# Later places for the weighing of gathered rows, in thirds, and a later division of the attention output

## The chip, the cores and the metric

The kernel runs on one core of one Trainium2 chip. The metric is the device time of one execution in microseconds, the median of a few runs. The engines are called PE (TensorE), ACT (ScalarE), DVE (VectorE), POOL (GpSimd) and SP (SyncE). Each works through its own list of instructions in the order in which the program wrote it, and waits on semaphores that the others raise.

## What is computed

A patch embedding and a first attention-like layer make 64 x 132 = 8448 tokens of 64 channels. Then comes the layer in which nearly all the time lies: for each of 8 heads, every token picks 16 of 4096 table rows by a product-key search, and its key and value are the mean of those rows, weighted by a softmax over the 16 scores. Causal attention runs over these keys and values. Cut to that layer:

```
q  = (x @ Wq) / 8                                # 8 heads of 64
kv_scores, indices = product_key_top16(x)        # softmax weights and 16 of 64*64 rows for each head
k  = sum(kv_scores * keys_table[indices])        # per token and head
v  = sum(kv_scores * values_table[indices])
out = softmax(causal(q @ k.T)) @ v
h  = h + out @ Wo
```

## The kernel before

The program has a front part (patches and the first layer), a main part and a final part (the output projection). The change lies in the main part alone. Its order is written out by hand for each engine, all engines running through the same numbered slots.

Tokens go in 22 blocks of 384, three tiles of 128 each (numbered by t). A block takes 160 slots; the hardware loop holds two blocks and runs 11 times. Five of the eight heads are "dense": for each of 32 chunks of the table (one chunk a slot) PE builds scores (L948, L952), ACT takes their exponent into wt (L1080), and PE multiplies wt with the table chunk (L923). DVE supplies the masks for it, drop (L1294), one for four slots, in each slot that divides by four and eight slots ahead of PE's use. PE in slot c needs wt of slot c-2, and its scores the freed bank of slot c-3.

Three heads, g0, g1 and g2, are "gathered": DVE lists the 16 row numbers of every token (row_of, L1256), POOL fetches them with 16 indirect DMAs for each tile (L809), one for each of the 16 picks, and the rows are summed by their shares. That makes 9 tiles with 144 gathers in a block; below they are called tile 0 to tile 8. There are three buffers rows[t], so POOL may start a tile only when the third tile before it has been weighed, and a head only when its row_of is known. In the slot WEIGH[n] and those behind it, tile n is summed: ACT multiplies picks 0 to 3 with their shares in slots W+1 and W+2 (L1050, it waits there for the landing of all 16 gathers), DVE then adds picks 4 to 15 in twelve scalar_tensor_tensor instructions (L1279) in slots W and W+1, which wait for ACT's second half, PE sums and turns the four partial sums in slot W+8 (L918), ACT copies the result out in slot W+9 (L1059), and SP stores it in slot WEIGH of the head's last tile + 11.

Beside this run, in phases of 20 slots, the selection of another head (function select, stages 0 to 19, begun 57 slots ahead of the block, so that stage 0 of a phase lies in a slot that is 3 modulo 20) and the attention of a head of an earlier block (function attend, stage = slot modulo 20). The row numbers come in stage 17 of a gathered head, on DVE in slot 140 (g0, for the next block), 20 (g1) and 80 (g2). In a dense head's selection DVE makes the distances near (stages 12 to 14, L1183), folds them (stages 15 to 18, L1191, L1199, L1202) into rank (L1205), which PE needs five slots later (L848); in between, stage 11 (L1178) waits for an exponent that ACT makes in a slot three further on, and stage 14 for a logarithm that ACT makes two slots further on. In attend, ACT makes the reciprocal sums inv_sums (L1042) in slot 19 of the phase, and DVE divides with them (oT, L1313) in its slot 16, so DVE must lag by three slots there. SP stores oT in slot 19, and PE's slot 4 of the next phase waits for oT.

On DVE the order within a slot is: mask, attend, select, weigh.

Of the kernel before, what the change touches and what calls it, by code (L numbers as in the profile page):

```python
# [21 lines left out]
GROUP = 4  # L22
# [7 lines left out]
PHASES = (("d", 0), ("g", 0), ("d", 1), ("g", 1), ("d", 2), ("d", 3), ("g", 2), ("d", 4))  # L30
ATTENDS = (("d", 3, 1), ("g", 2, 1), ("d", 4, 1), ("d", 0, 0), ("d", 1, 0), ("g", 0, 0), ("d", 2, 0), ("g", 1, 0))
LEAD = 57
WEIGH = (6, 23, 39, 54, 71, 86, 108, 123, 136)
COMMON = (("top", 6), ("cut", 6), ("top2", 6), ("cand", 1), ("idx2", 1), ("best", 3))
AFTER = (("cand1", 3), ("best2", 3), ("cand2", 3), ("picked", 1))
STAGES = {"d": COMMON + AFTER + (("place", 1), ("key", 1), ("near", 3), ("shift", 1), ("near8", 3), ("near4", 1), ("near2", 1)),
# [456 lines left out]
def main(nc, ctx, sb, sem, bank, env):  # L493
# [11 lines left out]
    with ExitStack() as local:  # L505
# [593 lines left out]
        def _(dve):  # L1099
# [168 lines left out]
                    after_step("g_inv")  # L1268
                    nc.vector.tensor_tensor(share[j][:], weight[:].bitcast(f32), g_inv[:].unsqueeze(2).broadcast_to([128, TILES, TOP]), ALU.mult)

            def weigh(i, g, t, half):
                j = g % NG
                if half == 0:
                    dve.wait_ge(s["scaled"], i * (6 * NG) + (3 * g + t + 1))
                for r in ((4,), (8, 12))[half]:
                    for y in range(4):
                        if r > 4 and y % 2 == 0:
                            dve.wait_ge(s["summed"], 8 * (3 * g + t) + r - 8 + y + 2)
                        last = nc.vector.scalar_tensor_tensor(out=part[t][:, y, :], in0=rows[t][:, r + y, :], scalar=share[j][:, t, r + y:r + y + 1],  # L1279
                                                              in1=part[t][:, y, :], op0=ALU.mult, op1=ALU.add)  # L1280
                        if r < 12:
                            last.then_inc(s["summed"], 1)
                if half == 1:
                    last.then_inc(s["weighed"], 1)

            def mask(i, e, m):
# [10 lines left out]
            def attend(i, m, sub):  # L1297
                n = i * (2 * HEADS) + m
                if sub == 4:
                    dve.wait_ge(s_sim[0], n + 1)  # L1300
                    nc.vector.tensor_reduce(negmax[:, 0:2, :].rearrange("p b k -> p (b k)"),
                                            Bk[0:HALF, 0:396].rearrange("p (k t) -> p k t", t=HALF), AX.X, ALU.max, negate=True)
                if sub == 6:
                    dve.wait_ge(s_sim[1], n + 1)
                    nc.vector.tensor_reduce(negmax[:, 2, :], Ck[0:HALF, 0:198].rearrange("p (k t) -> p k t", t=HALF), AX.X, ALU.max,
                                            negate=True).then_inc(s["negmax2"], 1)
                if sub == 7:
                    dve.wait_ge(s["negmax2"], n + 1)
                    nc.vector.tensor_tensor(negmax[:, :, 1], negmax[:, :, 1], negmax[:, :, 2], ALU.min).then_inc(s["negmax"], 1)  # L1309
                if sub == 16:  # L1310
                    dve.wait_ge(s["inv_sums"], n + 1)
                    dve.wait_ge(d_o, i * (32 * HEADS) + 16 * (m + 1))
                    nc.vector.tensor_tensor(oT[:], Ck[0:C, 0:ATT], inv_sums[:], ALU.mult).then_inc(s["o_sb"], 1)  # L1313
# [17 lines left out]
            with dve.Fori(0, NBLK // 2) as i:  # L1331
                for q in range(2):
                    for slot in range(SLOTS):
                        d, c = slot // CHUNKS, slot % CHUNKS
                        e = q * ND + d
                        if c % GROUP == 0:
                            mask(i, e + (c // GROUP + 2) // GROUPS, (c // GROUP + 2) % GROUPS)
                        attend(i, q * HEADS + slot // PHASE, slot % PHASE)
                        select(i, *selecting(q, slot))
                        for y in range(2):  # L1340
                            if slot - y in WEIGH:
                                w = WEIGH.index(slot - y)
                                weigh(i, q * NG + w // 3, w % 3, y)

                dve.drain()
                dve.wait_ge(s["step"], step(2, 2, "near4"))
# [137 lines left out]
```

## Time and profile before

| | us |
|---|---|
| median of 3 runs | 6018.2 (6013.81 to 6024.13) |
| the profiled execution: its time | 6009.31 |
| its span, first to last instruction | 6007.6 |
| PE busy in it | 5134.1 (85%) |
| DVE busy | 4739.9 (79%) |
| POOL busy | 4018.8 (67%) |
| ACT busy | 3069.8 (51%) |

The main part's loop fills about 467 to 5811 us of the span; the rest is the front and the final part. "Busy" leaves out the time in which an engine only issues, branches or waits, so that an engine may be unable to go faster though it is busy for two thirds of the time. TensorE's granted clock has a mean of 0.914 of full speed over the span.

### The profile page before, as it was taken

The page shows a single profiled execution, that of the slowest core. Times are in us where ns is not written, and L with a number is a line of the kernel's source. Part 1 is how long each engine was busy: PE and PEld are TensorE (multiplying, and loading weights), DVE is VectorE, ACT ScalarE, POOL GpSimd, SP SyncE. Part 2 cuts the span into 40 slices and gives each one's busy share as a digit, 9 for nine tenths or more (in the row PEclk, how much of TensorE's full clock was granted, in tenths as well). Part 3 has the DMA queues.
Part 4 walks back from the last instruction along what each step waited for, and adds up shares of the span by engine and source line. Part 5 has one row for each costly group of instructions (what it writes and reads, how often), then busy time and mean ns, then how long its engine had stood idle before and what let it go on. Part 6 is the DMA issues. An engine that isn't in the chain of part 4 may idle for free. (4 is left out here: it accounts for less than half of the span.)

```text
span 6007.6 us, 112456 instructions
## 1 busy us (share of the span) xinstructions
PE 5134.1 (85%) x27121; PEld 3392.4 (56%) x27121; DVE 4739.9 (79%) x22539; ACT 3069.8 (51%) x7946; POOL 4018.8 (67%) x3206
## 2 busy tenths in 40 slices
PE   5547888898988988988899888898988889988978
PEld 3434555555555655555555555565555555555547
DVE  4568888888878987888788888887888878888860
ACT  2324555555555655555555555555555555555540
POOL 0007787787877877878778777787787877877830
PEclk7558999999999999999999999999999999999985
DMA  3015655555655656555555565555555655556534
GB/s 85 16 46 139 156 151 143 159 151 145 158 137 151 162 142 159 154 150 151 144 151 153 147 162 143 152 158 146 145 154 147 160 137 154 154 139 164 150 105 146
DMA packets 525578, 850.97 MB, mean 142 GB/s; under 512 B 218349, under 2 KB 400305, under 8 KB 510705
## 3 DMA queue, kind: packets, MB, share of 16 engines
q1 hardware_dynamic: 423537, 635.61, 39.8%
q0 software_dynamic: 101376, 207.82, 13.0%
q8 instruction: 255, 4.18, 0.3%
q14 instruction: 410, 3.36, 0.2%
HBM read 726.37 MB, written 79.00 MB: 134 GB/s over the span
## 5 line engine op out<-in xcount | busy, mean ns | idle before, releaser
L809 POOL DMA_INDIRECT rows<-tabg,row_of x3168 | 4005.5, 1264 | 1746.4 <-issue 1398.4
L923 PE MATMUL bank<-wt,tbl 128*128 128x384 f32 x7044 | 2938.3, 500 | 263.2 <-ACT wt L1080 262.3
L1080 ACT ACTIVATE wt<-bank 128x384 f32<-128x384 f32 x3520 | 1721.4, 490 | 1701.0 <-PE bank L952 1626.2
L923 PEld LDWEIGHTS bank<-wt,tbl 128*128 128x128 f32 x7044 | 1271.4, 195 | 527.2 <-ACT wt L1080 292.5
L948 PE MATMUL bank<-pairs,sel_score 128*128 128x384 f16 x3520 | 1171.0, 333 | 28.1 <-issue 22.4
L952 PE MATMUL bank<-drop,out 128*128 128x384 f16 x3520 | 1166.4, 331 | 5.6 <-DVE drop L1294 5.6
L1294 DVE TENSOR_TENSOR drop<-rep 128x1536 f16<-128x1536 f16 x882 | 831.9, 943 | 42.1 <-issue 30.8
L1279 DVE SCALAR_TENSOR_TENSOR part<-rows,share,part 128x128 f32<-128x128 f32 x2376 | 653.7, 340 | 50.1 <-ACT part L1050 49.3
L952 PEld LDWEIGHTS bank<-drop,out 128*128 128x128 f16 x3520 | 351.3, 100 | 491.9 <-issue 470.2
L948 PEld LDWEIGHTS bank<-pairs,sel_score 128*128 128x128 f16 x3520 | 362.2, 103 | 317.9 <-issue 58.9
L1313 DVE TENSOR_TENSOR oT<-bank,inv_sums 64x396 f32<-64x396 f32 x179 | 100.5, 561 | 557.5 <-ACT inv_sums L1042 554.2
L1050 ACT ACTIVATE part<-rows,share 128x128 f32<-128x128 f32 x792 | 272.9, 396 | 440.4 <-DMA rows<-tabg,row_of 440.1
L1183 DVE TENSOR_TENSOR near<-key_of,key 128x2048 uint16<-128x2048 uint16 x336 | 399.1, 1213 | 0.0
L1029 ACT ACTIVATE prob<-bank,negmax 66x66 f32<-66x66 f32 (+1 forms) x1074 | 307.3, 344 | 154.3 <-DVE negmax L1309 153.7
L918 PEld LDWEIGHTS bank<-ident,part 128*128 128x128 f32 x1584 | 208.6, 201 | 149.8 <-issue 132.0
L918 PE MATMUL bank<-ident,part 128*128 128x128 f32 x1584 | 229.2, 290 | 67.1 <-DVE part L1279 65.4
L904 PE MATMUL bank<-pT,v_s 66*128 66x132 f32 x1074 | 248.8, 315 | 10.0 <-issue 7.5
L888 PE MATMUL bank<-kT,qT 128*66 128x66 f32 (+1 forms) x2148 | 254.2, 256 | 0.0
L888 PEld LDWEIGHTS bank<-kT,qT 128*66 128x66 f32 x2148 | 202.9, 144 | 54.6 <-issue 48.7
L1116 DVE FIND_INDEX8 idx<-val,S 128x8 uint32<-128x64 f32 x1074 | 229.3, 214 | 0.0
L904 PEld LDWEIGHTS bank<-pT,v_s 66*128 66x128 f32 x1074 | 188.8, 207 | 70.8 <-issue 29.7
L1117 DVE MATCH_REPLACE8 S<-val,S 128x64 f32<-128x64 f32 x1074 | 218.9, 204 | 0.0
(188 smaller groups left out, 6635.1 us busy)
## 6 DMA issues: line engine op xcount, KB each, us to landing
tbl<-in_table SPq DMA_DIRECT2D x448, 512.0 KB
rep<-rk_d SPq DMA_DIRECT2D x444, 384.0 KB
rows<-tabg,row_of POOLq DMA_INDIRECT x3168
pairs<-split SPq DMA_DIRECT2D x888, 48.0 KB
rep<-rk_d SPq DMA_DIRECT2D x444, 48.0 KB
kv_d<-kv_s SPq DMA_DIRECT2D x111, 192.0 KB
kT<-kv_d SPq DMA_DIRECT2D x180, 99.0 KB
ya<-yT_d SPq DMA_DIRECT2D x180, 99.0 KB
```

What stands on the lines that cost most here:

```text
L809: pool.indirect_dma_start(rows[t][:, r, :], None, tabg[x], bass.IndirectOffsetOnAxis(ap=row_of[x][:, t, r:r + 1], axis=0)).then_inc(d_rows ...
L888: last = nc.tensor.matmul(dst[0:HALF, lo:lo + wide], qT[:, b * T + a * HALF:b * T + a * HALF + HALF], kT[:, b * T:b * T + wide], start=Fal ...
L904: nc.tensor.matmul(Ck[:, b * T:(b + 1) * T], v_s[:, 2 * b, :], pT[:, b * 198:b * 198 + T], start=True, stop=False)
L918: last = nc.tensor.matmul(Gb, part[t][:, y, :], ident[:], start=(y == 0), stop=(y == 3))
L923: last = nc.tensor.matmul(kv_b[p][:, 0:BLK], tbl[p][:, c, :], wt[c % 4][:], start=(c == 0), stop=(c == CHUNKS - 1))
L948: nc.tensor.matmul(score_b[c % 3][:, 0:BLK], sel_score[:, c % 8, :], pairs[p][:, z // 2, z % 2, :], start=True, stop=False)
L952: nc.tensor.matmul(score_b[c % 3][:, 0:BLK], out16[:], drop[(c // GROUP) % RING][:, c % GROUP, :], start=False, stop=True).then_inc(s["sco ...
L1029: last = nc.scalar.activation(prob[:, b * 198 + lo:b * 198 + lo + wide], src[0:HALF, at + lo:at + lo + wide], ACT.Exp, bias=negmax[:, b, a ...
L1080: nc.scalar.activation(wt[c % 4][:], score_b[c % 3][:, 0:BLK], ACT.Exp).then_inc(s["probs"], 1)
L1183: nc.vector.tensor_tensor(near[:, t].rearrange("p (a k) r -> p a k r", a=2), key_of[:], key[:, t].unsqueeze(2).broadcast_to([128, 2, NK, T ...
L1279: last = nc.vector.scalar_tensor_tensor(out=part[t][:, y, :], in0=rows[t][:, r + y, :], scalar=share[j][:, t, r + y:r + y + 1], in1=part[t ...
L1294: nc.vector.tensor_tensor(drop[m % RING][:], rep0[p][:, g:g + GROUP, :], rep1[p][:, z % 2, :].unsqueeze(1).broadcast_to([128, GROUP, BLK]) ...
```

## The change

The nine slots in which gathered tiles are weighed move 2 to 11 slots later (by 2, 2, 3, 5, 6, 7, 4, 7 and 11). All that is counted from WEIGH moves with them: ACT's halves, PE's turning, ACT's copy and SP's store. The twelve DVE sums of a tile, four and eight in two slots before, are four, four and four in three slots. On DVE, in a slot that doesn't divide by four, the weighing now stands ahead of the selection's stage; in a slot with a mask it stays behind it. DVE's division of the attention output moves from slot 16 to slot 18 of its phase. PE's, ACT's, POOL's and SP's code is otherwise the same.

```
-WEIGH = (6, 23, 39, 54, 71, 86, 108, 123, 136)
+WEIGH = (8, 25, 42, 59, 77, 93, 112, 130, 147)
...
-            def weigh(i, g, t, half):
+            def weigh(i, g, t, third):
                 j = g % NG
-                if half == 0:
+                if third == 0:
                     dve.wait_ge(s["scaled"], i * (6 * NG) + (3 * g + t + 1))
-                for r in ((4,), (8, 12))[half]:
-                    for y in range(4):
-                        if r > 4 and y % 2 == 0:
-                            dve.wait_ge(s["summed"], 8 * (3 * g + t) + r - 8 + y + 2)
-                        last = nc.vector.scalar_tensor_tensor(out=part[t][:, y, :], in0=rows[t][:, r + y, :], scalar=share[j][:, t, r + y:r + y + 1],
-                                                              in1=part[t][:, y, :], op0=ALU.mult, op1=ALU.add)
-                        if r < 12:
-                            last.then_inc(s["summed"], 1)
-                if half == 1:
+                r = 4 * third + 4
+                for y in range(4):
+                    if third and y % 2 == 0:
+                        dve.wait_ge(s["summed"], 8 * (3 * g + t) + 4 * third - 4 + y + 2)
+                    last = nc.vector.scalar_tensor_tensor(out=part[t][:, y, :], in0=rows[t][:, r + y, :], scalar=share[j][:, t, r + y:r + y + 1],
+                                                          in1=part[t][:, y, :], op0=ALU.mult, op1=ALU.add)
+                    if third < 2:
+                        last.then_inc(s["summed"], 1)
+                if third == 2:
                     last.then_inc(s["weighed"], 1)
...
-                if sub == 16:
+                if sub == 18:
                     dve.wait_ge(s["inv_sums"], n + 1)
                     dve.wait_ge(d_o, i * (32 * HEADS) + 16 * (m + 1))
                     nc.vector.tensor_tensor(oT[:], Ck[0:C, 0:ATT], inv_sums[:], ALU.mult).then_inc(s["o_sb"], 1)
...
                         attend(i, q * HEADS + slot // PHASE, slot % PHASE)
-                        select(i, *selecting(q, slot))
-                        for y in range(2):
+                        if c % GROUP == 0:
+                            select(i, *selecting(q, slot))
+                        for y in range(3):
                             if slot - y in WEIGH:
                                 w = WEIGH.index(slot - y)
                                 weigh(i, q * NG + w // 3, w % 3, y)
+                        if c % GROUP:
+                            select(i, *selecting(q, slot))
```

## Rows read from the trace of the kernel before

**Rows 1.** Waits of all engines: engine, line, releaser: us in total, times, longest.

```profile
POOL rows L809 <- issue: 1398.4, 3147, 439.7
DVE oT L1313 <- ACT inv_sums L1042: 554.2, 167, 12.5
...
ACT part L1050 <- DMA rows<-tabg,row_of: 440.1, 99, 11.7
POOL rows L809 <- DVE row_of L1256: 348.0, 21, 18.3
...
PE bank L923 <- ACT wt L1080: 262.3, 56, 8.7
DVE total L1178 <- ACT top_exp L1006: 221.7, 29, 12.0
PE bank L848 <- DVE rank L1205: 207.0, 91, 15.8
...
PE bank L918 <- DVE part L1279: 65.4, 80, 1.2
```

**Rows 2.** Windows over two block cycles of POOL; columns: engine busy (instructions), clock, DMA.

```profile
core 0: us, PE busy (x) PEld busy (x) DVE busy (x) ACT busy (x) POOL busy (x), PEclk, DMA share, GB/s
2643.18:2868.85 225.67, 202.06 (x1069) 130.85 (x1066) 192.90 (x942) 124.19 (x327) 182.15 (x143) 0.97 0.59 156
2868.85:2885.41 16.56, 11.27 (x46) 6.99 (x47) 8.64 (x45) 6.91 (x17) 0.00 (x0) 0.69 0.16 47
2885.41:3111.50 226.09, 204.62 (x1081) 132.70 (x1079) 193.98 (x949) 125.72 (x331) 182.49 (x144) 0.97 0.60 157
...
2885.41:3127.50 242.09, 215.90 (x1126) 139.66 (x1125) 202.62 (x994) 132.50 (x348) 182.52 (x144) 0.95 0.57 151
```

**Rows 3.** Timeline of POOL at a block's end: start, us, instruction, idle before, releaser.

```profile
2866.59 0.94 POOL L809 DMA_INDIRECT rows<-tabg,row_of  x1 [0.30 <-issue]
2867.83 0.94 POOL L809 DMA_INDIRECT rows<-tabg,row_of  x1 [0.30 <-issue]
2885.42 0.94 POOL L809 DMA_INDIRECT rows<-tabg,row_of  x1 [16.64 <-DVE row_of L1256]
2886.67 1.38 POOL L809 DMA_INDIRECT rows<-tabg,row_of  x1 [0.31 <-issue]
```

**Rows 4.** Timeline of ACT in the same stretch, slots 137 to 139.

```profile
2873.02 0.69 ACT L1050 ACTIVATE part<-rows,share 128x128 f32<-128x128 f32 x2 [11.58 <-DMA rows<-tabg,row_of]
2873.62 0.47 ACT L1080 ACTIVATE wt<-bank 128x384 f32<-128x384 f32 x1
...
2875.98 0.53 ACT L1042 ACTIVATE inv_sums<-ln_sums 64x396 f32<-64x396 f32 x1
```

**Rows 5.** Timeline of DVE in the same stretch, from the division of slot 136 on.

```profile
2876.63 0.56 DVE L1313 TENSOR_TENSOR oT<-bank,inv_sums 64x396 f32<-64x396 f32 x1 [12.42 <-ACT inv_sums L1042]
2877.12 0.54 DVE L1238 TENSOR_TENSOR chosen<-packed,picked 128x384 f32<-128x384 f32 x1
2877.58 1.12 DVE L1279 SCALAR_TENSOR_TENSOR part<-rows,share,part 128x128 f32<-128x128 f32 x4
2878.63 0.84 DVE L1247 MAX8 sixteen<-chosen 128x8 f32<-128x64 f32 x6
2879.40 2.16 DVE L1279 SCALAR_TENSOR_TENSOR part<-rows,share,part 128x128 f32<-128x128 f32 x8
...
2884.28 0.18 DVE L1256 TENSOR_SCALAR row_of<-sixteen 128x48 uint32<-128x48 uint32 x1
```

**Rows 6.** Groups by line: count, busy us, mean ns, idle before and releasers.

```profile
L809 POOL DMA_INDIRECT rows<-tabg,row_of x3168 | 4005.5, 1264 | 1746.4 <-issue 1398.4 <-DVE row_of L1256 348.0
```

**Rows 7.** The tile rows: count, duration ns min/median/max, first and last start us.

```profile
L809 POOL DMA_INDIRECT rows<-tabg,row_of x3168: 939/947/3867, 465.9 to 5777.2; - x198
```

**Rows 8.** Timeline of PE: the first matmuls that wait for ACT in the same stretch.

```profile
2874.14 1.65 PE L923 MATMUL bank<-wt,tbl 128*128 128x384 f32 x2 [8.57 <-ACT wt L1080]
2875.58 1.53 PE L872 MATMUL bank<-ya,wqs 128*128 128x396 f32 x2
```

**Rows 9.** Timeline of DVE in a dense phase, from division (slot 96) to rank (slot 101).

```profile
3051.61 0.56 DVE L1313 TENSOR_TENSOR oT<-bank,inv_sums 64x396 f32<-64x396 f32 x1 [2.44 <-ACT inv_sums L1042]
3052.09 2.35 DVE L1183 TENSOR_TENSOR near<-key_of,key 128x2048 uint16<-128x2048 uint16 x2
3054.36 0.15 DVE L1187 TENSOR_TENSOR shift<-val,ln_total 128x3 f32<-128x3 f32 x1
...
3059.58 0.56 DVE L1205 TENSOR_TENSOR rank<-near 128x384 f16<-128x384 uint16 x1
```

**Rows 10.** Timeline of PE at slot 106, where it takes that rank.

```profile
3060.38 0.33 PE L848 MATMUL bank<-ident,rank 128*128 128x128 f16 x3 [1.31 <-DVE rank L1205]
```

**Rows 11.** Timeline of ACT at the end of the last block: tile 8's rows.

```profile
5783.54 0.69 ACT L1050 ACTIVATE part<-rows,share 128x128 f32<-128x128 f32 x2 [11.51 <-DMA rows<-tabg,row_of]
```

## The prediction

> **What bounds the kernel now.** I began with the shares of busy time, and they mislead: PE is busiest, and POOL, at 67%, looks idle a third of the time. The view of the waits corrects that [rows 1]: POOL's idle time is either "issue", 0.30 us behind every gather, or 348.0 us in 21 waits for row_of. It waits for nothing else, so POOL's list is a stream without slack, interrupted once in a block. The timeline of POOL shows the interruption [rows 3]: the last gather of a block begins at 2867.83 us, the next at 2885.42, after 16.64 us for row_of. The windows give the whole cycle [rows 2]: 225.67 us (one record short of 144 gathers) and 226.09 us of gathering, 16.56 us of waiting, 242.09 us in all; in that time DVE is busy for 202.62 us, PE for 215.90, ACT for 132.50. A cycle of POOL is thus the longest of the four even without its wait.
>
> Why row_of is late is read from the timelines of ACT and DVE in the same stretch. ACT in slot 137 waits 11.58 us for tile 8's rows, until 2873.02 us, 4.2 us after the end of the last gather [rows 3, 4]. Its inv_sums of slot 139 stand behind that wait; DVE sits in slot 136 for 12.42 us, for that inv_sums, at the division [rows 5]. Then DVE works through slots 136 to 140, tile 8's sums among it (1.12 + 2.16 us), and comes to row_of at 2884.28, 11.3 us after the landing. So the period is a loop: nine tiles gathered, tile 8 landed, ACT slot 137, DVE slot 136, row_of, nine tiles. PE's waits hang on it: 8.57 us at slot 140 in this block, and its matmuls are slower just after (two at L923 take 1.65 us) [rows 8], in a window whose mean clock is 0.69 against 0.97 [rows 2].
>
> **The change part by part.**
>
> *Weighing later.* Tile 8 goes from slot 136 to 147, so ACT's wait for its rows goes from slot 137 to 148, behind slot 139's inv_sums and, on DVE, behind row_of in slot 140. That cuts the loop. What remains ahead of row_of is tile 7's landing, at ACT's slot 131. From ACT's slot 137 to row_of it takes 11.3 us now; the six slots more are some 7 us (about 1.3 us a slot: 202 us of PE's work by 160), the sums of tile 8 (3.3 us) fall out, and the landing adds up to 4.2 us: about 19 us after tile 7's last gather. Tile 8's sixteen gathers take 25 us meanwhile (226.09 / 9). row_of is then known 6 us early, and POOL does not wait. For g2 (row_of in slot 80, nearest landing tile 4 in slot 78) and g1 (slot 20) the distance is larger. Removed: 21 waits, 348.0 us.
>
> The new places are 16 to 21 slots apart, and a tile takes 25 us, 17.8 slots of 160, so no tile is asked for long before it has landed. The buffers come free later, too: tile n + 3 needs tile n weighed, and that has the gathers of two tiles, 50 us, behind tile n's last gather, of which landing, ACT and DVE use some 15. I cost it at nothing; the cover is those 35 us. SP's store of a gathered head moves from slots 50, 97 and 147 to 53, 104 and 158, on its queue past a table load and a store of keys; its first reader, the load of attention's keys in slot 7 of the next phase, stands nine slots (12 us) behind the last of these. Nothing.
>
> *What POOL pays for running on.* A gather takes 947 ns in the median but 1264 in the mean [rows 6, 7]. The gathers beside an idle DVE are 0.94 us (two in [rows 3]), the one at 2886.67, beside a mask, 1.38. The stretch is (1264 - 947) x 144 = 45.6 us a block. While POOL waits, DVE does 8.64 us of work that stretches nothing today; while it gathers, DVE does 193 us [rows 2]. Priced alike, the 8.64 us add 45.6 x 8.64 / 193 = 2.0 us a block. Bounds: 0, if that work happens to be of the harmless kinds, and 8.64, if each of its microseconds holds a gather. I take 2.0, because it has the mix of today.
>
> The Trainium skill speaks against the change here: "SBUF — State Buffer", section "SBUF: two separate sides", says that a DMA issued from POOL cannot have its descriptors written while DVE runs certain wide operations, and waits for all of each. By that rule, taken at its full price, the wait removed would partly come back as longer gathers; this is a rival below.
>
> *Division in slot 18.* DVE's 554.2 us of waiting for inv_sums [rows 1] are partly the loop above, partly 2 to 3 us a phase, as the 2.44 us of [rows 9]. Two slots later, the near operations of slots 96 and 97 (2.35 + 0.15 us) stand ahead of the wait and fill it. From the division to the end of rank it is 3060.14 - 3051.61 = 8.5 us, and becomes 6.0; PE, which waits 1.31 us for that rank [rows 10], doesn't. Of the 207.0 us in which PE waits for rank (9.4 a block) I expect about 6 to go. What stays is at slot 66: tile 3's sums, in slots 59 to 61, now lie just ahead of the rank of slot 61 (4 us of them in the chain), where they lay in 54 and 55. The later oT has PE's slot 24 as its reader, six slots on; no cost.
>
> *Thirds, and one slot more.* A tile is finished in slot W + 2, where it was W + 1, and PE turns it in W + 8 as before. DVE's lag, 3 to 6 slots, uses most of that. PE waits 65.4 us there now, 3.0 a block; I allow up to 3 us more a block. Selection behind the weighing costs nothing by itself, since the same twelve sums and stages stand in the same slots. New pairs of neighbours on PE (turning in slot 50 just behind a split copy, in 138 behind a score copy) I price between 0 and 1 us each.
>
> *PE's own pace.* Is anything then slower than POOL? Of the 242.09 us, PE's waits for wt are 262.3 / 22 = 11.9, the low clock after them some 3, rank gives 6 back, turning takes 3 and the new pairs 1: 242.1 - 11.9 - 3 - 6 + 4 = 225. DVE has 203 us of work. POOL's 228 (225.7 + 0.3 + 2.0) lies above both, narrowly above PE's.
>
> **The sum**, against the profiled execution (6009.3 us):
> - 21 waits of row_of gone: -348.0, of which the usual 0.3 us each comes back: +6
> - stretch: 22 x 2.0 = +44
> - tail: the last gather begins at 5777.2 us [rows 7], tile 8's rows are used at 5783.54 [rows 11] in slot 137; 23 slots of the block follow now and 12 after the change. Eleven slots of 1.3 us, less what PE is late by: -11.
>
> Together -309: 5700 us. The median of the runs is 0.15% above the profiled one, so 5709; I say 5710. Bounds of this case: stretch 0, 5665; a wait of 2 us left in each cycle, 5755.
>
> **The rivals.**
>
> 1. *PE and DVE set the pace.* They lag each other by a fixed few slots, so that each local crowding is paid; my 225 leans on estimates of a few microseconds. If rank at slot 66, turning and ACT's waits for late tiles add 5 to 12 us, the period is 230 to 237: 5760 to 5910, typically 5820. For it: PE's and POOL's sums are 3 us apart. Against it: the wait for wt that goes is PE's largest.
>
> 2. *Longer gathers eat the gain.* At the full price of DVE's 8.64 us the stretch is 22 x 8.64 = 190 instead of 44: 5855. This is what the rule named above would give. Against it: the 193 us of DVE's work beside gathers cost only 45.6 today.
>
> 3. *row_of still gates POOL*, because tile 7's landing or DVE's crowded slots 130 to 140 make it late: with half the wait left, 8 us x 21 = 170 us more, 5880.
>
> 4. *Slower: DVE's lateness takes the place.* PE's slot W + 8 has one slot less for each of nine tiles, 9 x 1.3 = 11.7 us a block, the rank of slot 66 waits for 4 us of sums more, and ACT's waits for rows (440.1 us in 99 times now, mostly two tiles of a block) spread over all nine at 1 to 3 us instead of vanishing. On 227 us (242.1 less wt's and the clock's 15) that makes 252 at most: +10 x 22, 6240, typically 6100. It decides when DVE trails PE by more than six slots at each turning. Against it: DVE trails by less in a phase whose division doesn't wait.
>
> That the change does nothing would need row_of to hang on something else than ACT's slot 137; [rows 4, 5] leave little room.
>
> **How the numbers follow.** POOL's own pace 0.62 (5710); rival 1 0.17; rival 2 0.07; rival 3 0.05; rival 4 0.06; nothing 0.03. The range takes in the first case's bounds and rivals 1 and 2 down to their typical times: 5660 to 5860. A difference of 0.2% (12 us) is about what a measurement of this kernel can tell from none. Faster by more 0.91, within 0.2% 0.03, slower 0.06.
>
> **What would show it.** Right: POOL's waits for row_of nearly gone; a window of one cycle of 144 gathers near 228 us, with a mean gather near 1278 ns; ACT's waits for rows short and at other tiles; DVE's waits for inv_sums well under 300 us, PE's for rank under 120, at slot 66. Wrong: a POOL that waits for weighed buffers or row_of, a gather mean above 1300 ns, or PE waiting longer for rank and for DVE's sums than now.

## The result and the profile after

The changed kernel takes 5636.5 us in the median (5636.15 to 5636.56, 4 runs) against 6016.95 (6013.81 to 6024.13, 4 runs) for the kernel before: a ratio of 0.9366, 95% interval 0.935 to 0.9382. The gain is 380 us; 308 was forecast, and the time lies 24 us below the range. The profiled execution has a span of 5634.8 us, against 6007.6 before.

The waits of all engines in the kernel after (engine, line, releaser: us in total, times, longest), to be laid beside [rows 1]:

```profile
POOL rows L809 <- issue: 1399.5, 3168, 434.3
...
DVE part L1279 <- ACT part L1050: 333.0, 105, 9.4
ACT part L1050 <- DMA rows<-tabg,row_of: 214.3, 93, 4.8
...
PE bank L848 <- DVE rank L1205: 130.9, 76, 15.8
...
PE bank L923 <- ACT wt L1080: 100.2, 96, 3.2
...
PE bank L918 <- DVE part L1279: 80.8, 99, 1.6
DVE oT L1313 <- ACT inv_sums L1042: 70.6, 45, 6.9
```

POOL has no wait for row_of left; 348.0 us in 21 waits were the largest single thing to go. All 3168 gathers follow the one before by "issue" alone. PE's wait for wt (262.3 to 100.2) and DVE's for inv_sums (554.2 to 70.6) fell too; how much of the latter is the division's is told below. A wait that grew is DVE's for ACT's half of the sums, from 49.3 to 333.0 us. In the kernel before it was:

```profile
DVE part L1279 <- ACT part L1050: 49.3, 45, 4.5
```

POOL's timeline at the end of a block, beside [rows 3] (start, us, instruction, idle before and releaser): the next block begins without a pause.

```profile
2706.29 0.94 POOL L809 DMA_INDIRECT rows<-tabg,row_of  x1 [0.30 <-issue]
2707.53 1.30 POOL L809 DMA_INDIRECT rows<-tabg,row_of  x1 [0.30 <-issue]
2709.14 0.94 POOL L809 DMA_INDIRECT rows<-tabg,row_of  x1 [0.30 <-issue]
```

The windows over two cycles of POOL in the kernel after, beside [rows 2] (busy time of each engine, then clock and DMA):

```profile
core 0: us, PE busy (x) PEld busy (x) DVE busy (x) ACT busy (x) POOL busy (x), PEclk, DMA share, GB/s
2482.87:2707.54 224.67, 208.44 (x1112) 135.09 (x1110) 199.07 (x973) 130.22 (x344) 180.78 (x145) 0.98 0.62 162
2707.54:2932.62 225.08, 211.65 (x1142) 137.87 (x1141) 204.71 (x1016) 133.61 (x351) 181.20 (x145) 0.99 0.62 163
```

The group line of its gathers, beside [rows 6], and their row in the view of the tile, beside [rows 7]:

```profile
L809 POOL DMA_INDIRECT rows<-tabg,row_of x3168 | 3992.8, 1260 | 1399.5 <-issue 1399.5
```

```profile
L809 POOL DMA_INDIRECT rows<-tabg,row_of x3168: 940/947/6177, 460.6 to 5417.2; - x198
```

A cycle was 242.09 us and is 225: the 16.56 us of waiting are gone, and DVE's and PE's work of that stretch now runs beside gathers without making them longer on the whole (1264 to 1260 ns). The span divides at the first and the last gather: 460.6 us ahead of the first (5.3 less than before; over all the kernels, whose front part is the same, it is 460.6 to 467.4), 4956.6 between them (5311.3 before: 354.7 less), 217.6 from the start of the last to the end (230.4 before: 12.8 less). The three add up to the 372.8 us by which the profiled span fell.

### The profile page after: what moved, and what is told of

Same layout as the page of the kernel before. It is cut to its first block and busy times, and to the rows that moved or that the text cites. A ratio compares the mean times of both kernels' runs of the same rounds, so it can differ in the third digit from the quotient of the medians.

```text
span 5634.8 us, 112456 instructions
## 1 busy us (share of the span) xinstructions
PE 5009.7 (89%) x27121; PEld 3322.2 (59%) x27121; DVE 4724.5 (84%) x22539; ACT 3055.8 (54%) x7946; POOL 4006.1 (71%) x3206
## 5 line engine op out<-in xcount | busy, mean ns | idle before, releaser
L809 POOL DMA_INDIRECT rows<-tabg,row_of x3168 | 3992.8, 1260 | 1399.5 <-issue 1399.5
L923 PE MATMUL bank<-wt,tbl 128*128 128x384 f32 x7044 | 2883.9, 491 | 101.0 <-ACT wt L1080 100.2
L923 PEld LDWEIGHTS bank<-wt,tbl 128*128 128x128 f32 x7044 | 1244.1, 191 | 370.2 <-ACT wt L1080 143.4
L948 PE MATMUL bank<-pairs,sel_score 128*128 128x384 f16 x3520 | 1155.5, 328 | 18.0 <-issue 10.2
L952 PE MATMUL bank<-drop,out 128*128 128x384 f16 x3520 | 1152.4, 327 | 5.7 <-DVE drop L1294 5.7
L1279 DVE SCALAR_TENSOR_TENSOR part<-rows,share,part 128x128 f32<-128x128 f32 x2376 | 664.0, 342 | 333.0 <-ACT part L1050 333.0
L918 PE MATMUL bank<-ident,part 128*128 128x128 f32 x1584 | 224.3, 285 | 88.1 <-DVE part L1279 80.8
L904 PE MATMUL bank<-pT,v_s 66*128 66x132 f32 x1074 | 231.3, 297 | 1.6 <-ACT pT L1037 1.6
L1151 DVE MATCH_REPLACE8 cand<-best,cand 128x64 f32<-128x64 f32 x1074 | 212.5, 205 | 0.0
L897 PEld LDWEIGHTS bank<-ident,prob 66*66 66x66 f32 x1611 | 135.5, 115 | 129.7 <-issue 84.1
```

The costliest lines, as they stand in the source:

```text
L809: pool.indirect_dma_start(rows[t][:, r, :], None, tabg[x], bass.IndirectOffsetOnAxis(ap=row_of[x][:, t, r:r + 1], axis=0)).then_inc(d_rows ...
L918: last = nc.tensor.matmul(Gb, part[t][:, y, :], ident[:], start=(y == 0), stop=(y == 3))
L923: last = nc.tensor.matmul(kv_b[p][:, 0:BLK], tbl[p][:, c, :], wt[c % 4][:], start=(c == 0), stop=(c == CHUNKS - 1))
L948: nc.tensor.matmul(score_b[c % 3][:, 0:BLK], sel_score[:, c % 8, :], pairs[p][:, z // 2, z % 2, :], start=True, stop=False)
L952: nc.tensor.matmul(score_b[c % 3][:, 0:BLK], out16[:], drop[(c // GROUP) % RING][:, c % GROUP, :], start=False, stop=True).then_inc(s["sco ...
```

## The experiments

Theory 1 (the prediction's): the stream of POOL's gathers sets the time, and tile 8's place interrupted it. Theory 2: what stretches a gather is the length of DVE's runs of sums. Theory 3: it is which gather happens to meet which of DVE's instructions. Theory 4, formed after the first twelve runs: a held gather gets its turn at a gap between DVE's instructions, or when one comes that doesn't hold it.

### Tile 8 alone, and everything but tile 8

In the kernel before:

```
-WEIGH = (6, 23, 39, 54, 71, 86, 108, 123, 136)
+WEIGH = (6, 23, 39, 54, 71, 86, 108, 123, 147)
```

> The kernel before with one number changed: tile 8 is weighed from slot 147 instead of 136. Theory 1 (the stream of gathers is the bound, and only tile 8's place interrupts it): POOL's waits for row_of fall from 16.6 us a block to under 2 us, and the time to 5665 to 5710 us (6017 - 348 + 6 - 11, plus 0 to 44 us of longer gathers). Rival (the gain comes from DVE and PE: the later division, the thirds and the other eight places): the waits for row_of stay above 8 us a block and the time stays above 5850 us.

In the changed kernel:

```
-WEIGH = (8, 25, 42, 59, 77, 93, 112, 130, 147)
+WEIGH = (8, 25, 42, 59, 77, 93, 112, 130, 136)
```

> The changed kernel with tile 8 alone put back to slot 136. Theory 1: the loop closes again, POOL waits 10 to 17 us for row_of in each block, 5870 to 6020 us. Rival: the other parts carry the gain, and the time stays under 5750 us.

Measured: 5801.68 us (ratio 0.9645, 0.9625 to 0.9664) and 5945.98 us (0.9882, 0.9864 to 0.99). The group lines of the gathers, tile 8 alone and then all but tile 8:

```profile
L809 POOL DMA_INDIRECT rows<-tabg,row_of x3168 | 4063.9, 1283 | 1485.5 <-issue 1397.1 <-DVE row_of L1256 88.3
```

```profile
L809 POOL DMA_INDIRECT rows<-tabg,row_of x3168 | 4025.4, 1271 | 1671.7 <-issue 1397.3 <-DVE row_of L1256 274.3
```

Tile 8's place alone brings 217 of the 380 us; without it the other eight places, the thirds, DVE's order and the division bring 71. The rest comes only with both together. The waits for row_of follow tile 8: 348.0 before, 88.3 with it alone moved, 274.3 with it alone back. The second run is within what theory 1 expected; the first, at 4.0 us of waits a block, lies between the two forecasts (under 2, above 8) and meets neither. With tile 8 alone moved the mean gather does rise, 1264 to 1283 ns, 58 us in all. That is near the stretch of 44 us that was priced, but that it has that cause isn't shown: a pause on POOL that adds or moves no work on DVE shifts the gathers by 50 us (below).

### The thirds and the division undone

The changed kernel with four and eight sums in two slots again (weigh as it was, two slots), and with the division in its old slot:

```
-                        for y in range(3):
+                        for y in range(2):
```

> The changed kernel with the sums in two slots again (4 and 8), all else as changed. Theory 2 (a gather is held by a run of sums on DVE, and runs of eight hold it longer than runs of four, which is why the gathers did not lengthen): the mean gather rises from 1260 ns to 1285 to 1300 ns, and the time, at 144 x 22 gathers, by 80 to 125 us to 5715 to 5760 us. Rival (the work that DVE did while POOL waited is of kinds that hold no gather, so the thirds have no part in it): mean gather 1255 to 1265 ns, 5625 to 5650 us.

```
-                if sub == 18:
+                if sub == 16:
                     dve.wait_ge(s["inv_sums"], n + 1)
```

> The changed kernel with the division back in slot 16. Theory 1: DVE waits more for inv_sums (200 to 400 us instead of 71) and PE more for rank (180 to 250 us instead of 131), but both lie in the slack beside the stream of gathers: 5625 to 5660 us. Rival (DVE and PE set the pace): 2.5 us in each of 8 phases comes back, up to 20 us a block: 5750 to 6050 us.

Measured: 5692.25 us (0.9465, 0.9446 to 0.9484) with halves, 5632.71 us (0.9365, 0.9347 to 0.9383) with the division in slot 16. The group line of the gathers with halves:

```profile
L809 POOL DMA_INDIRECT rows<-tabg,row_of x3168 | 4044.0, 1277 | 1405.8 <-issue 1405.8
```

The waits with the division in slot 16:

```profile
DVE oT L1313 <- ACT inv_sums L1042: 384.2, 132, 8.4
...
PE bank L848 <- DVE rank L1205: 224.6, 110, 15.8
...
POOL rows L809 <- DVE row_of L1256: 44.0, 30, 8.4
```

The later division takes 314 us of DVE's waits for inv_sums and 94 us of PE's waits for rank away and is worth nothing (4 us, within the intervals). Theory 1's forecast is met in its numbers, but those waits don't lie wholly beside POOL's stream. Undone, the division makes POOL wait 44.0 us for row_of, and the gathers happen to be 49 us shorter (1245 ns), so that the two cancel. The thirds are worth 56 us, and nearly all of it is gathers: 1277 ns against 1260, 51 us. Both forecasts for halves are missed: theory 2 wanted 1285 ns and 5715 us at least, its rival 1265 and 5650 at most.

### Fewer gathers, and pauses between them

Eight gathers a tile, picks 8 to 15 using the rows of picks 0 to 7:

```
-                    for r in range(TOP):
+                    for r in range(TOP // 2):
...
-                    act.wait_ge(d_rows[t], i * (512 * NG) + 256 * (g + 1))
+                    act.wait_ge(d_rows[t], i * (256 * NG) + 128 * (g + 1))
...
-  in0=rows[t][:, r + y, :]
+  in0=rows[t][:, (r + y) % (TOP // 2), :]
```

> The changed kernel with 8 gathers a tile instead of 16; picks 8 to 15 are computed with the rows of picks 0 to 7, so the computation is the same in size and its output is another. It shows how fast PE, DVE and ACT go when the stream of gathers is out of the way. Theory 1 (the stream is what bounds the changed kernel): the time falls by more than 60 us, to 5300 to 5570 us (212 to 222 us a block). Rival (PE and DVE's own pace is the 225 us that the prediction estimated, and bounds the changed kernel just as much): 5600 to 5640 us.

All gathers, but POOL drained ahead of each block's first gather, or of each tile's:

```
             def gather(i, b, x):
+                if x == 0:
+                    pool.drain()
```

> The changed kernel with a drain of POOL ahead of each block's first gather: no work is added or moved on DVE, the stream of gathers only starts a little later against it. Theory 3 (which gather meets which run of DVE's work decides how long the gathers are, so that a shift alone changes their mean, either way): the mean gather moves by 5 ns or more from 1260 ns, and the time by 15 to 65 us from 5636, up or down. Rival (the stretch is a price for each kind of DVE work, whenever it comes): mean gather 1257 to 1263 ns, 5630 to 5650 us.

```
+                    pool.drain()
                     for r in range(TOP):
```

> The same drain ahead of each of the nine tiles' gathers. Theory 3: a different mean gather again, 5 ns or more from 1260, up or down. Rival: mean gather 1257 to 1263 ns; the drains alone cost 22 x 9 times their length, up to 60 us at 0.3 us each.

Measured: 5476.54 us (0.9115, 0.91 to 0.913), 5699.28 us (0.9471, 0.9455 to 0.9487) and 6541.12 us (1.0857, 1.0832 to 1.0882). The first is as theory 1 expected. With half the gathers POOL has slack, as its waits show, and the rest of the kernel runs at its own pace, 218 us a block (from one block's inv_sums on ACT to the next one's):

```profile
POOL rows L809 <- DVE row_of L1256: 2054.3, 65, 44.4
...
POOL rows L809 <- issue: 911.3, 1497, 437.7
...
POOL rows L809 <- DVE part L1279: 227.2, 22, 10.6
```

The pauses cost POOL 108.5 and 945.7 us (the idle time before the gathers, 1508.0 and 2345.2, against 1399.5; at most 60 was expected of the second), and the kernel 63 and 905. The gathers got 49.8 and 42.8 us shorter; with these taken off, a pause on POOL is paid about one for one, so POOL's stream is the bound of the changed kernel. One surprise is in the group lines: the same DVE work stretches the gathers less.

```profile
L811 POOL DMA_INDIRECT rows<-tabg,row_of x3168 | 3943.0, 1245 | 1508.0 <-issue 1508.0
```

```profile
L810 POOL DMA_INDIRECT rows<-tabg,row_of x3168 | 3950.0, 1247 | 2345.2 <-issue 2345.2
```

This is what theory 3 expected: a shift alone moves the mean.

### Other orders of the same DVE work

The changed kernel with all twelve sums of a tile in one run in slot W + 1; with select ahead of weigh in every slot; and with the sums one by one, each behind an instruction of the selection:

```
-                    for y in range(4):
+                for r in (4, 8, 12):
+                    for y in range(4):
```

> The changed kernel with all twelve sums of a tile in one run, in the second of its slots. Theory 2 (a run of sums holds a gather, and the longer the more): mean gather above 1285 ns (1260 with runs of four, 1277 with 4 and 8), time above 5715 us. Rival (the 56 us of the version with halves come from where the sums stand, not from the length of the run): 1260 to 1278 ns, 5630 to 5695 us.

```
-                        if c % GROUP == 0:
-                            select(i, *selecting(q, slot))
+                        select(i, *selecting(q, slot))
                         for y in range(3):
```

> The changed kernel with the selection's stage ahead of the weighing in every slot, as before the change. Both theories: the same sums in runs of four, DVE's order alone differs: 5620 to 5660 us, mean gather 1250 to 1270 ns. If the order were what shortens the gathers: above 5670 us.

```
+                def issue(*args, **kw):
+                    made = getattr(nc.vector, name)(*args, **kw)
+                    if queue:
+                        queue.pop(0)()       # one sum
+                    return made
```

> The changed kernel with the four sums of a slot put one by one behind the instructions of the selection's stage, so that there are hardly runs. Theory 2: mean gather 1215 to 1245 ns; at 3168 gathers 45 to 140 us less, 5500 to 5595 us, unless PE and DVE's own pace is met first. Rival (each sum holds a gather for its own length wherever it stands): mean gather 1255 to 1265 ns, 5625 to 5650 us.

Measured: 5736.13 us (0.9551, 0.9535 to 0.9567), 5762.7 us (0.9582, 0.9565 to 0.9599) and 5670.8 us (0.944, 0.9424 to 0.9455), with mean gathers of 1284, 1285 and 1261 ns. The group lines of the first two:

```profile
L809 POOL DMA_INDIRECT rows<-tabg,row_of x3168 | 4068.0, 1284 | 1406.0 <-issue 1406.0
```

```profile
L809 POOL DMA_INDIRECT rows<-tabg,row_of x3168 | 4071.4, 1285 | 1449.6 <-issue 1401.7 <-DVE row_of L1256 47.9
```

The run of twelve alone came out about as theory 2 wanted (above 1285 ns and 5715 us). The other two speak against it: runs of four with the selection ahead cost the same as runs of twelve, where both theories had expected 5620 to 5660 us, and hardly any runs give the mean of the changed kernel's runs of four (1261 ns against the 1215 to 1245 that theory 2 wanted). Without DVE's new order within the slot the changed kernel is 126 us slower: 78.6 of longer gathers and 47.9 of waits for row_of. Since a shift alone moves the gathers by 50 us, the 51 us of the thirds and the 78.6 of the order are what each is worth in this kernel, and not a price that would hold elsewhere.

### One run broken, and masks in halves

```
-WEIGH = (8, 25, 42, 59, 77, 93, 112, 130, 147)
+WEIGH = (8, 25, 42, 62, 77, 93, 112, 130, 147)
```

> The changed kernel with tile 3 weighed from slot 62 instead of 59, so that its sums stand behind the rank of slot 61 and not ahead of it. In the trace of the changed kernel the longest gather (6.17 us) meets the run of DVE's work there, and PE waits for that rank at slot 66. If the run is what holds it: no gather above 5.2 us in that place, 2 to 3.5 us a block less in gathers (mean 1236 to 1246 ns), PE's waits for rank under 100 us (131), 5555 to 5600 us. Rival (the scatter of alignment swallows it): mean gather 1250 to 1285 ns, 5610 to 5700 us, with less waiting for rank.

```
+                for x in (0, 2):
+                    last = nc.vector.tensor_tensor(drop[m % RING][:, x:x + 2, :], rep0[p][:, g + x:g + x + 2, :],
+                                                   rep1[p][:, z % 2, :].unsqueeze(1).broadcast_to([128, 2, BLK]), ALU.is_ge)
```

> The changed kernel with every mask made in two instructions of half the size. If a gather waits for the one instruction that runs when it comes: the 12 us a block that masks hold gathers for fall to about 7, mean gather 1215 to 1235 ns, 5500 to 5570 us, as far as PE and DVE's own pace (5477 us with half the gathers) allows. Rival (a gather waits until DVE's run of such instructions ends): mean gather 1250 to 1280 ns, 5620 to 5700 us.

Measured: 5592.01 us (0.9291, 0.9275 to 0.9306) and 5602.45 us (0.93, 0.9285 to 0.9316), mean gathers of 1243 and 1245 ns; the first is as expected if the run holds the gather, the second lies between its two forecasts and decides nothing. Both are faster than the changed kernel. What tile 3's sums did in slots 59 to 61 is read from the changed kernel's timelines, POOL and then DVE:

```profile
2818.89 6.17 POOL L809 DMA_INDIRECT rows<-tabg,row_of  x1 [0.30 <-issue]
2825.36 1.32 POOL L809 DMA_INDIRECT rows<-tabg,row_of  x1 [0.31 <-issue]
2826.99 0.94 POOL L809 DMA_INDIRECT rows<-tabg,row_of  x1 [0.30 <-issue]
```

```profile
2818.92 0.95 DVE L1199 TENSOR_TENSOR near<-near 128x1536 uint16<-128x1536 uint16 x1
2819.79 0.94 DVE L1294 TENSOR_TENSOR drop<-rep 128x1536 f16<-128x1536 f16 x1
2820.65 0.55 DVE L1202 TENSOR_TENSOR near<-near 128x768 uint16<-128x768 uint16 x1
2821.12 2.18 DVE L1279 SCALAR_TENSOR_TENSOR part<-rows,share,part 128x128 f32<-128x128 f32 x8
2823.23 0.54 DVE L1205 TENSOR_TENSOR rank<-near 128x384 f16<-128x384 uint16 x1
2823.70 0.54 DVE L1208 TENSOR_TENSOR sc_lo<-sc,sc_hi 128x384 f16<-128x384 f32 x1
2824.16 0.84 DVE L1112 MAX8 val<-S 128x8 f32<-128x64 f32 x6
2824.93 0.93 DVE L1294 TENSOR_TENSOR drop<-rep 128x1536 f16<-128x1536 f16 x1
2825.79 0.56 DVE L1301 TENSOR_REDUCE negmax<-bank 66x6 f32<-66x396 f32 x1
```

Each instruction here begins some 0.08 us before the one ahead ends. The gather that began at 2818.89 ends at 2825.06, 0.82 us behind the end of sc_lo (2824.24), after which a MAX8 follows; the next ends at 2826.68, 0.82 us behind the end of the mask (2825.86), after which a reduction follows. The first of the two was passed over at the ends of twelve instructions. In the changed kernel 1311 gathers took over 1.02 us, and each ended behind the end of a DVE instruction, by 0.82 us in the median (0.73 to 0.88 from the 1st to the 99th percentile). No held gather was passed over at a gap, that is where DVE's next instruction begins after the one ahead has ended. From this comes theory 4, and the next runs put it to the test.

### Gaps put in

Each of a slot's four sums waits for the one before to be complete; or the folds of near wait for each other, and the near work behind a mask waits for the mask:

```
-                    if third and y % 2 == 0:
-                        dve.wait_ge(s["summed"], 8 * (3 * g + t) + 4 * third - 4 + y + 2)
+                    if y:
+                        dve.wait_ge(s["summed"], 11 * (3 * g + t) + 4 * third + y)
+                    elif third:
+                        dve.wait_ge(s["summed"], 11 * (3 * g + t) + 4 * third)
...
-                    if third < 2:
+                    if third < 2 or y < 3:
                         last.then_inc(s["summed"], 1)
```

> The changed kernel in which each of a tile's four sums in a slot waits for the sum just ahead of it to be complete, so that DVE's instructions there stand a little apart (about 0.1 us) where they overlapped by 0.08 us. Theory 4 (a held gather gets its turn at any gap between DVE's instructions, and at the end of a run of instructions that follow each other at once; within a run it is mostly passed over): in the traces so far no gather was ever held across a gap. Then no gather is held across one here, the hold by the sums falls, the mean gather comes to about 1220 ns and the time to 5510 to 5580 us. Theory 3 alone (only which gather meets which instruction counts, gaps are indifferent): gathers are passed over at these gaps as often as before, the mean lies in the scatter of 1243 to 1285 ns, the time at 5590 to 5720 us. DVE pays some 0.1 us for each of 81 waits in a block, 8 to 10 us of its 205, which could show as later sums.

```
                     for t in range(TILES):
+                        if t:
+                            after_step("near8", t - 1)
...
                     after_step("near4")
+                    dve.wait_ge(s["dropped"], masks[0])      # stage 17; in stage 13 likewise
...
+                masks[0] = i * (2 * ND * GROUPS) + (e * GROUPS + m + 1)      # in mask
```

> The changed kernel with such waits in the dense heads' selection instead: the second and third fold of near (L1191) wait for the one before, and in the two stages that follow a mask directly with near work (stages 13 and 17) the first instruction waits for the mask to be complete. Some 20 waits a block, 2 to 3 us of DVE. Theory 4: the two longest runs are broken, the mean gather comes to about 1215 ns, the time to 5500 to 5570 us. Theory 3 alone: 1243 to 1285 ns, 5590 to 5720 us.

> Both kinds of waits on the kernel with tile 3 weighed in slot 62 (mean gather 1243 ns, 5592 us). Theory 4: about 1190 ns, which is 215 us a block for POOL; PE's own pace of 218 us a block, seen with half the gathers, then takes over, and the time is 5470 to 5540 us. Theory 3 alone: 5550 to 5680 us.

Measured: 5716.3 us (0.9502, 0.9482 to 0.9522), 5556.61 us (0.9234, 0.9215 to 0.9253) and 5739.68 us (0.9536, 0.9515 to 0.9557). The group lines of the gathers, in that order:

```profile
L809 POOL DMA_INDIRECT rows<-tabg,row_of x3168 | 3795.1, 1198 | 1671.2 <-issue 1387.8 <-DVE row_of L1256 281.6 <-DVE part L1281 1.8
```

```profile
L809 POOL DMA_INDIRECT rows<-tabg,row_of x3168 | 3723.1, 1175 | 1587.9 <-issue 1388.8 <-DVE row_of L1262 199.1
```

```profile
L809 POOL DMA_INDIRECT rows<-tabg,row_of x3168 | 3552.2, 1121 | 1935.5 <-issue 1389.5 <-DVE row_of L1262 543.0 <-DVE part L1287 3.0
```

All three means lie below the 1243 to 1285 ns of every kernel without the gaps, and further down than expected (1220, 1215, 1190): theory 4 holds, theory 3 alone doesn't. POOL's waits in these kernels aren't what shortens the gathers: with half the gathers POOL waits 2281.5 us, and the mean is 1261 ns. At the same place as above, with the folds apart, a gap of 0.03 us behind the mask ends the hold (POOL, then DVE):

```profile
2788.09 1.69 POOL L809 DMA_INDIRECT rows<-tabg,row_of  x1 [0.30 <-issue]
2790.09 1.08 POOL L809 DMA_INDIRECT rows<-tabg,row_of  x1 [0.30 <-issue]
```

```profile
2787.15 0.95 DVE L1203 TENSOR_TENSOR near<-near 128x1536 uint16<-128x1536 uint16 x1
2788.02 0.95 DVE L1302 TENSOR_TENSOR drop<-rep 128x1536 f16<-128x1536 f16 x1
2789.00 0.56 DVE L1208 TENSOR_TENSOR near<-near 128x768 uint16<-128x768 uint16 x1
2789.47 2.18 DVE L1285 SCALAR_TENSOR_TENSOR part<-rows,share,part 128x128 f32<-128x128 f32 x8
```

The gather that began at 2788.09 ends at 2789.78, 0.81 us behind the mask's end (2788.97). The times came out as expected only for the folds. With the sums apart, one sum follows another after 0.387 us instead of 0.263, in 81 places of a block: 10 us more for DVE, row_of comes late, and POOL gets 197.7 us of shorter gathers and pays 283.4 of new waits. POOL no longer sets the pace alone there; that DVE's list does is inferred from those waits, not tested. With both kinds of gaps the gathers are shorter still and the waits longer.

With the folds apart POOL has slack too (199.1 us of waits), and PE waits 208.0 us for rank:

```profile
PE bank L848 <- DVE rank L1211: 208.0, 78, 16.1
DVE part L1285 <- ACT part L1050: 207.6, 68, 6.8
```

The last run moves tile 3's sums to slot 62 there:

> The kernel with the folds apart (5557 us, mean gather 1175 ns, POOL waiting 199 us for row_of, PE 208 us for rank) and tile 3 weighed in slot 62 instead of 59, so that its sums no longer stand ahead of the rank of slot 61. If PE's waits for that rank now set the pace, since POOL has slack: the waits fall by some 50 to 100 us, as they fell from 131 to 83 when tile 3 was moved in the changed kernel, and the time comes to 5450 to 5520 us. If DVE's whole list sets it, with row_of at its end: within 10 us of 5557.

Measured: 5489.14 us (0.913, 0.9114 to 0.9146), 147 us below the changed kernel and the fastest of the kernels with all gathers. The waits:

```profile
PE bank L848 <- DVE rank L1211: 136.4, 78, 16.1
DVE part L1285 <- ACT part L1050: 136.1, 67, 7.2
POOL rows L809 <- DVE row_of L1262: 129.7, 31, 6.4
```

PE's waits for rank fall by 72 us and the time by 67, as was expected if that rank sets the pace; that DVE's whole list does, which would have left the time at 5557, is out. DVE's waits for ACT's half of the sums fall by as much (207.6 to 136.1), and POOL's for row_of by 69, so which of these chains is the bound there isn't separated.

### The account of all runs

For each kernel with all gathers: what the gathers' busy time and POOL's other waits (row_of, part, pauses) differ from the changed kernel's, and what the median differs, in us. The first follows from the group lines, the second from the times.

| kernel | mean gather, ns | gathers | waits | sum | median |
|---|---|---|---|---|---|
| before | 1264 | +13 | +348 | +361 | +380 |
| tile 8 alone | 1283 | +71 | +88 | +159 | +165 |
| all but tile 8 | 1271 | +33 | +274 | +307 | +309 |
| halves | 1277 | +51 | 0 | +51 | +56 |
| division in 16 | 1245 | -49 | +44 | -5 | -4 |
| twelve in a run | 1284 | +75 | 0 | +75 | +100 |
| select first | 1285 | +79 | +48 | +127 | +126 |
| one by one | 1261 | +1 | +24 | +25 | +34 |
| pause a block | 1245 | -50 | +109 | +59 | +63 |
| pause a tile | 1247 | -43 | +946 | +903 | +905 |
| tile 3 in 62 | 1243 | -56 | 0 | -56 | -44 |
| masks in halves | 1245 | -48 | +15 | -33 | -34 |
| sums apart | 1198 | -198 | +283 | +86 | +80 |
| folds apart | 1175 | -270 | +199 | -71 | -80 |
| both, tile 3 in 62 | 1121 | -441 | +546 | +105 | +103 |
| folds, tile 3 in 62 | 1172 | -281 | +130 | -151 | -147 |

The sums in this table lie within 25 us of every median, 14 of the 16 within 12. This is bookkeeping and no test: an engine's busy and idle time add up to its stretch whatever sets the pace. It shows where each difference lies, in longer gathers or in waits. That POOL sets the pace in the changed kernel is shown by the pauses and the half gathers; where its waits are long, as with the sums apart, what it waits for has a part in it.

## Why the prediction was right, and where not

- *What bounds the kernel*: right. "A stream without slack, interrupted once in a block" is what tile 8 moved and moved back shows for the kernel before, and the pauses and the half gathers for the changed one.
- *Tile 8's place*: right, -348.0 to nothing. It isn't tile 8 alone, though: with only tile 8 moved, 88.3 us of waits stay. DVE's order and the division have a part in taking those away (47.9 and 44.0 us come back without them); the share of the other eight places wasn't measured.
- *What POOL pays for running on, +44*: this is the step that failed. The gathers got 12.7 us shorter, so the term was 57 us too high, most of the 72 us by which the gain was missed; the rest is in the next point. For the edit it was worked out for its size was near: tile 8 alone makes the gathers 58 us longer than before (4063.9 - 4005.5), though with a scatter of 50 us that may be luck. But the thirds and DVE's order were priced at nothing for the gathers ("since the same twelve sums and stages stand in the same slots"), while undoing them gives +51 and +79 us of gathers. The amount of DVE's work beside the gathers doesn't set their length; how that work is chained and which gather meets it does. So the bound of nothing at the lower end had no reason behind it: the term could fall below nothing, and the low end of 5660 rested on it.
- *Tail, -11*: -12.8. *Profile to median, +9*: the profiled execution is 5636.56 and the median 5636.5, so that term was nothing here. The front, not in the sum, gave 5.3, which is within its scatter.
- *Division in slot 18*: its mechanism is right in direction (oT 70.6 where "well under 300" was forecast), and worth nothing here, because the 44.0 us of POOL's waits that it removes are paid back in longer gathers. PE's wait for rank came to 130.9, just above the 120 forecast; that tile 3's sums in slots 59 to 61 hold that rank up is shown by the 82.8 us left when they move to 62.
- *Thirds, one slot more*: PE's wait for the turning rose from 65.4 to 80.8 us, 0.7 us a block where up to 3 were allowed. DVE's wait for ACT's half, 49.3 to 333.0 us, the prediction didn't have; POOL waits for no weighed buffer, so it cost nothing that shows.
- *PE's own pace, 225*: too high; 218 a block with half the gathers. Rival 1 was thus further off than the 3 us of the text. Rival 3 is out (no wait for row_of at all), and rival 4's lateness too: PE waits 15 us more for DVE's sums and 76 us less for rank.
- *Rival 2*, and the rule of the Trainium skill, "SBUF — State Buffer", section "SBUF: two separate sides": the page says that POOL and a DVE instruction of certain kinds exclude each other for the whole of the instruction. The traces agree in that some kinds of DVE instruction hold a gather to an instruction's end (it ends 0.82 us behind that) and reductions don't. They go further in one point: the longest hold lasted through thirteen instructions (6.17 us). On a second point the same page, in "Who interferes with whom", can be read two ways: it tells of a probe in which a tensor_tensor did not stall a DMA, and has one with two SBUF inputs contend with what POOL reads. Here masks and near work, both tensor_tensor, do hold the gathers; whether it is by the reading of the row numbers, no run shows. The full price of DVE's 8.64 us a block, 190 us in all, was not paid: the gathers got shorter.

What stays open: where one holding instruction follows another at once, some held gathers are let in between them and most are not (98 against 412 between two sums of the changed kernel). It varies with the instruction that follows: over all kernels, where it overlapped the one ahead, every held gather was let in ahead of chosen (892), shift (729) and row_of (656), and none ahead of rank (272). Why is not settled.

## What to carry to other kernels

An engine that issues small DMAs can be the bound at 71% busy: look at what ends its idle time, and if that is "issue" throughout, price every change in its stream. Where a DVE instruction holds up such a stream, break its long runs at a few chosen places (a wait on the instruction before, or an instruction of a harmless kind in between), and no more than the engine that does them can afford: twenty gaps a block gained 80 us, eighty-one lost as much. Whenever an edit reorders the work beside a stream, give its stretch a range on both sides of nothing.

## What the runs showed of the hardware

- Over the 18 kernels, held gathers (over 1.02 us) were passed over at 20,693 ends of DVE instructions (leaving out a gather's first 0.11 us), and at none where the next instruction began after that end; 3095 of the holds ended at such a gap, 0.03 us being enough, the other 19,298 at an end that the next instruction overlapped. Where that next one was a MAX8, a reduction or a match's load behind a mask, a sum or sc_lo, the held gather was let in every time in 17 of the kernels (9497 cases); in the one with the sums put one by one between the selection's instructions, 549 times, and 50 times it wasn't.
- The mean of the same 3168 gathers ranged from 1243 to 1285 ns over orders and cuts of the same DVE work, and from 1121 to 1198 with gaps.
- A drain on POOL ahead of a gather costs about 5 us (108.5 us in 21 places, 945.7 in 197).
- A DVE instruction that waits for the one just ahead of it starts 0.12 us later than one that doesn't (0.387 against 0.263 us from sum to sum).
